# Down products of a mixture-of-experts stage in three rounded passes, from rows made in place in four PSUM banks

## What was changed

All seventeen down products are made in three rounded passes; their weights come with those of gate and up and are split with them. GpSimd now scales the silu rows by the routing weights (`scaled`), VectorE multiplies them by the up product in place, in the up product's PSUM bank, and ScalarE rounds and VectorE subtracts from that bank; so a bank is free once its row is split, there are four of them in the order `UP_BANK`, and the down product runs three steps behind. The bank that routing had is the fourth; routing and the turned output share one. The parts of the transposed input `x1T` have two buffers, used in turn, and the loop handles two batches in one pass. The first norm is applied by ScalarE as scale and offset (GpSimd makes the offset) and not by VectorE; the statistics and the last norm are spread over several steps. The router's sigmoid is taken from a tanh and not from an exponential and a reciprocal.

```diff
-UP_RING = 3
+UP_BANKS = 4
+UP_BANK = [0, 1, 2, 3, 0, 1, 2, 3, 0, 1, 2, 0, 3, 1, 0, 2, 3]
...
-        self.ps_up = [c.ps_bank[LAST_BANK["first up", 0]], c.ps_k[2], c.ps_bank[2]]
+        self.ps_up = [c.ps_bank[LAST_BANK["first up", 0]], c.ps_k[2], c.ps_bank[2], c.ps_sum]
...
+def take_offset(pool, r, b):
+    pool.wait_ge(r.scale_ready[0], b + 1)
+    pool.tensor_tensor(r.centre[:], r.moments[:, 0, :, 0], r.scale[:, 0, :], ALU.mult).then_inc(r.centre_ready, 1)
+    pool.wait_ge(r.centre_ready, b)
+    pool.tensor_tensor(r.offset[:], r.centre[:], r.minus_one[:], ALU.mult).then_inc(r.offset_ready, 1)
+
+def apply_scale(act, r, stream, b):
...
+    for t in range(TILES):
+        last = act.activation(r.x1[:, t, :], stream_tile(stream, b)(t), ACT.Identity,
+                              bias=r.offset[:, t:t + 1], scale=r.scale[:, 0, t:t + 1])
+    last.then_inc(r.x1_ready, 1)
...
-    act.activation(r.decay[:].rearrange("p t e -> p (t e)"), src[:, 0:TILES * EXPERTS], ACT.Exp,
-                   scale=-1.0).then_inc(r.decayed, 1)
+    act.activation(r.tanh[:].rearrange("p t e -> p (t e)"), src[:, 0:TILES * EXPERTS], ACT.Tanh,
+                   scale=0.5).then_inc(r.tanh_ready, 1)
...
-    LAG = 4
-    RING = 6
+    LAG = 3
...
-        LN_IN, TURN_X1, COPY_X1T, GATE, ROUTE, TURN_COMBINE, COPY_COMBINE = 1, 5, 5, 6, 7, 14, 14
-        COPY_Y, TURN_Y, SUM_Y, LN_OUT = 3, 5, 6, 13
+        IN_STATS, IN_MOMENTS, IN_SCALE, IN_NORM = 0, 1, 2, 4
+        TURN_X1, COPY_X1T, GATE, SELECT, TURN_COMBINE, COPY_COMBINE = 6, 6, 7, (8, 9, 11), 12, 12
+        SPLIT_X1T = 14
+        COPY_Y, TURN_Y, SUM_Y, Y_STATS, Y_MOMENTS, Y_NORM = 2, 3, 3, 6, 7, (12, 13)
...
# GpSimd
-                        pool.wait_ge(gated_done, NETS * b + s + 1)
+                        pool.wait_ge(silu_done, NETS * b + s + 1)
...
-                        pool.tensor_tensor(hidden[:, s % RING, :], gated[:, s % UP_RING, :], r.weights[:, e, :],
-                                           ALU.mult).then_inc(hidden_done, 1)
+                        pool.tensor_tensor(scaled[:, UP_BANK[s], :], silu[:, UP_BANK[s], :], r.weights[:, e, :],
+                                           ALU.mult).then_inc(scaled_done, 1)
...
# ScalarE
-                act.copy(hidden_high[:, j % SPLIT_RING, :], hidden[:, n % RING, :]).then_inc(hidden_highs, 1)
+                act.copy(hidden_high[:, n % SPLIT_RING, :], ps_up[UP_BANK[n]][:]).then_inc(hidden_highs, 1)
...
# VectorE
             def split_hidden(b, n):
...
-                dve.tensor_tensor(hidden_low[:, j % SPLIT_RING, :], hidden[:, n % RING, :],
-                                  hidden_high[:, j % SPLIT_RING, :].bitcast(F32), ALU.subtract
+                dve.tensor_tensor(hidden_low[:, n % SPLIT_RING, :], ps_up[UP_BANK[n]][:],
+                                  hidden_high[:, n % SPLIT_RING, :].bitcast(F32), ALU.subtract
                                   ).then_inc(hidden_split, 1)
...
-                dve.tensor_tensor(dst, silu[:, s % UP_RING, :], ps_up[s % UP_RING][:], ALU.mult).then_inc(gated_done, 1)
+            def weigh_up(b, n):
+                if n == 0:
+                    dve.wait_ge(silu_done, NETS * b + 1)
+                    src = silu[:, 0, :]
+                else:
+                    dve.wait_ge(scaled_done, EXPERTS * b + n)
+                    src = scaled[:, UP_BANK[n], :]
+                dve.wait_ge(up_ready, NETS * b + n + 1)
+                dve.tensor_tensor(ps_up[UP_BANK[n]][:], src, ps_up[UP_BANK[n]][:], ALU.mult
+                                  ).then_inc(hidden_done, 1)
...
+                    if s > 0:
+                        weigh_up(b, s - 1)
+                    if s > 1:
+                        split_hidden(b, s - 2)
+                    elif s == 0 and not first:
+                        split_hidden(b - 1, LAST)
...
# TensorE
-                    pe.wait_ge(gated_done, NETS * (b + db) + n + 1)
+                    pe.wait_ge(hidden_split, NETS * (b + db) + n + 1)
                 low_weights(1, ps_u)
                 high_weights(1, ps_u, r.x1T_high, False)
...
-                pe.matmul(ps_y[:], nets_down[:, n, :], hidden[:, n % RING, :],
-                          start=n == 0, stop=n == LAST).then_inc(down_done, 1)
+                high, low = hidden_high[:, n % SPLIT_RING, :], hidden_low[:, n % SPLIT_RING, :]
+                pe.wait_ge(hidden_highs, NETS * b + n + 1)
+                pe.matmul(ps_y[:], nets_low[:, n, 2, :], high, start=n == 0, stop=False)
+                pe.matmul(ps_y[:], nets_high[:, n, 2, :], high, start=False, stop=False)
+                pe.wait_ge(hidden_split, NETS * b + n + 1)
+                pe.matmul(ps_y[:], nets_high[:, n, 2, :], low, start=False, stop=n == LAST).then_inc(down_done, 1)
```

More of the change, by code:

```diff
@@ L136 @@
 NETS = EXPERTS + 1
-SPLITS = EXPERTS // 2
-SPLIT_RING = 4
+NET = 3
+SPLIT_RING = 6
 ROUTE_SCALE = 2.826
@@ L187, in build @@
         f = FirstNet(nc, whole, c)
[L188 to L191, removed]
+        attend = attention(nc, whole, r, c, f, stream, nets_high, nets_low, ident,
+                           x_tiles, xT, w_qkv, w_unit, w_nets, gate_wT, expert_bias, q_rows, k_rows)
+        feed = feed_forward(nc, whole, r, c, f, stream, nets_high, nets_low, ident, out_tiles)
         block = whole.enter_context(nc.Block())
@@ L376, in add_context, with take_stats, join_stats @@
                        ALU.add).then_inc(c.added, 1)
-def take_moments(dve, r, tile, i):
-    for t in range(TILES):
+def take_stats(dve, r, tile, i, tiles=range(TILES)):
+    for t in tiles:
         dve.bn_stats(r.stats[:, i, t, :], tile(t))
+def join_stats(dve, r, i):
     dve.drain()
@@ L396, in take_scale, with normalise, normalise_stream @@
                        ).then_inc(r.scale_ready[i], 1)
-def normalise(dve, r, dst, tile, b, i, done):
+def take_offset(pool, r, b):
[4 more added lines that the diff above has]
+def apply_scale(act, r, stream, b):
+    act.wait_ge(r.offset_ready, b)
+    act.wait_ge(r.x1_turned, b)
+    act.wait_ge(r.x1_kept, b)
+    for t in range(TILES):
+        last = act.activation(r.x1[:, t, :], stream_tile(stream, b)(t), ACT.Identity,
+                              bias=r.offset[:, t:t + 1], scale=r.scale[:, 0, t:t + 1])
+    last.then_inc(r.x1_ready, 1)
+def normalise(dve, r, dst, tile, b, i, done, tiles=range(TILES)):
     dve.wait_ge(r.scale_ready[i], b + 1)
-    for t in range(TILES):
+    for t in tiles:
         last = dve.tensor_scalar(dst[:, t, :], tile(t), r.moments[:, i, t, 0:1], r.scale[:, i, t:t + 1],
                                  ALU.subtract, ALU.mult)
-    last.then_inc(done, 1)
+    if TILES - 1 in tiles:
+        last.then_inc(done, 1)
 def stream_tile(stream, b):
     return lambda t: stream[:, bass.ds(b * TILES + t, 1), :].rearrange("p o d -> p (o d)")
-def normalise_stream(dve, r, stream, b, first):
-    if not first:
+def normalise_stream(dve, r, stream, b, first, tiles=range(TILES)):
+    if not first and 0 in tiles:
         dve.wait_ge(r.x1_turned, b)
         dve.wait_ge(r.x1_kept, b)
-    normalise(dve, r, r.x1, stream_tile(stream, b), b, 0, r.x1_ready)
+    normalise(dve, r, r.x1, stream_tile(stream, b), b, 0, r.x1_ready, tiles)
 def keep_x1(pool, r, stream, b):
@@ L896, in body @@
                                 act.wait_ge(r.x1T_ready, 1)
-                                round_x1T(act, r)
+                                round_x1T(act, r, 0)
                             if i == GATE_AFTER and last:
-                                decay_gates(act, r, small_bank(last, "gate", 0), 0)
+                                halve_tanh(act, r, small_bank(last, "gate", 0), 0)
                             if i == LAST_COMBINE_AFTER and last:
@@ L1185, in before, with bank_before @@
         return (0, n) if n >= 0 else (-1, n + STEPS)
-    def splits(s):
-        n = s - 2
-        return n > 0 and n % 2 == 1
+    def bank_before(s):
+        n = s - 1
+        while UP_BANK[n] != UP_BANK[s]:
+            n -= 1
+        return (0, n) if n >= 0 else (-1, n + NETS)
     with ExitStack() as ctx:
@@ L1285, in round_hidden, with body @@
             def round_hidden(b, n, first):
[L1286 to L1291, removed]
-                act.copy(hidden_high[:, j % SPLIT_RING, :], hidden[:, n % RING, :]).then_inc(hidden_highs, 1)
-            def body(b, first=False, last=False):
+                act.wait_ge(hidden_done, NETS * b + n + 1)
+                db, m = before(n, SPLIT_RING)
+                if not (first and db < 0):
+                    act.wait_ge(down_done, NETS * (b + db) + m + 1)
+                act.copy(hidden_high[:, n % SPLIT_RING, :], ps_up[UP_BANK[n]][:]).then_inc(hidden_highs, 1)
+            def body(b, half, first=False, last=False):
                 for s in range(STEPS):
+                    if s == COPY_Y and not first:
+                        copy_y(b - 1)
                     if s <= LAST:
@@ L1311, in body @@
                         stage_context(act, c, 2 * BATCHES - 1, c.ps_turned, True)
```

(110 more changed lines are left out.)

176 lines of the change are left out of this document (62 added, 114 removed).

## What the kernel has to compute

```python
x = _layernorm(x + attention(x, w_qkv))
gates = einsum('bsd,ed->bse', x, gate_w)
scores = sigmoid(gates)
_, inds = top_k(scores + expert_bias, 8)
selected = take_along_axis(scores, inds, axis=-1)
selected = selected / selected.sum(-1, keepdims=True) * 2.826
combine = einsum('bske,bsk->bse', one_hot(inds, 16), selected)
hg = einsum('bsd,eid->bsei', x, w_gate)
hu = einsum('bsd,eid->bsei', x, w_up)
h = silu(hg) * hu
y = einsum('bsed,bse->bsd', einsum('bsei,edi->bsed', h, w_down), combine)
y = y + shared_down(silu(shared_gate(x)) * shared_up(x))
out = _layernorm(x + y)
```

## The kernel as it stood

| | |
|---|---|
| median of 3 runs | 691.87 us (691.37 to 692.74) |
| span of the profiled execution | 690.9 us |
| TensorE busy | 670.3 us (97%) |
| VectorE busy | 577.2 us (84%) |
| ScalarE busy | 450.8 us (65%) |
| GpSimd busy | 359.9 us (52%) |
| chain that ended last, by engine | TensorE 84%, VectorE 9%, issue 2%, GpSimd 2%, ScalarE 2% |

### One profiled run, no edit

How to read it: one execution, slowest core, us unless ns; L and a number is a source line. 1 busy time by engine, 2 the same in 40 slices (tenths; PEclk the granted TensorE clock), 3 DMA queues, 4 the chain that set the end, 5 groups by cost and what they waited for, 6 DMA issues and landing times.

```text
span 690.9 us, 13789 instructions
## 1 busy us (share of the span) xinstructions
PE 670.3 (97%) x3632; PEld 373.6 (54%) x3632; DVE 577.2 (84%) x1109; ACT 450.8 (65%) x860; POOL 359.9 (52%) x405
## 2 busy tenths in 40 slices
PE   7899999999999999999999999999999999999995
PEld 3333343443433443334335777777777777777773
DVE  7979999999999999999954777978788797978564
ACT  2277888888889898888897545445454545445431
POOL 3042533526335253344335867766766867766673
PEclk8579999999999999999999999999999999999998
DMA  5344242423324142251305041140606032150601
GB/s 166 105 155 139 93 157 67 142 69 102 114 84 133 61 137 79 84 161 32 113 3 225 21 197 50 56 205 0 260 0 259 1 144 116 37 222 0 261 0 31
DMA packets 33368, 73.98 MB, mean 107 GB/s; under 512 B 3616, under 2 KB 13088, under 8 KB 29120
## 3 DMA queue, kind: packets, MB, share of 16 engines
q1 hardware_dynamic: 32528, 71.46, 29.5%
q0 software_dynamic: 816, 2.23, 1.1%
HBM read 57.69 MB, written 15.47 MB: 106 GB/s over the span
## 4 chain that ended last, share of the span: by engine, by line
PE 84%; DVE 9%; issue 2%; POOL 2%; ACT 2%; DVEq 0%; POOLq 0%; ACTq 0%
PE ps_sum L1021 16%; PE ps_bank L1001 11%; PE ps_bank L1420 10%; PE ps_k L1454 9%; DVE maxima L921 8%; PE ps_k L1420 7%; PE ps_bank L1417 5%; PE ps_k L1008 5%; PE ps_k L1417 4%; PE ps_turned L1001 4%; PE ps_k L1450 2%; PE ps_k L1447 2%; PE ps_k L1448 2%; PE ps_turned L1049 1%; PE ps_bank L1049 1%
## 5 line engine op out<-in xcount | busy, mean ns | idle before, releaser
L875 ACT ACTIVATE probs<-ps_k 128x512 f32<-128x512 f32 x500 | 265.6, 604 | 46.1 <-PE ps_k L1008 43.3
L921 DVE TENSOR_REDUCE maxima<-ps_bank 128x1 f32<-128x512 f32 x384 | 245.5, 682 | 19.5 <-PE ps_bank L1001 13.1
L1262 POOL TENSOR_TENSOR hidden<-gated,weights 128x512 f32<-128x512 f32 x128 | 188.3, 1488 | 92.7 <-DVE gated L1371 82.3
L1008 PE MATMUL ps_k<-q_aug,k_aug 32*128 32x512 f32 x500 | 161.7, 491 | 0.6
L1001 PE MATMUL ps_bank<-k_aug,q_aug 32*128 32x512 f32 x384 | 138.2, 499 | 6.2 <-DVE maxima L921 4.7
L1021 PE MATMUL ps_sum<-probs,v_ones 128*32 128x512 f32 x1024 | 138.2, 612 | 0.3 <-ACT probs L875 0.3
L1001 PEld LDWEIGHTS ps_bank<-k_aug,q_aug 32*128 32x128 f32 x384 | 57.3, 191 | 108.9 <-DVE maxima L921 84.2
L732 POOL TENSOR_TENSOR shift<-shift_raw,ones 16x128 fp32r<-16x128 f32 x31 | 13.9, 447 | 186.4 <-ACT shift_raw L840 186.4
L1307 ACT ACTIVATE silu<-ps_k 128x512 f32<-128x512 f32 x64 | 38.3, 598 | 80.8 <-PE ps_k L1420 80.6
L921 DVE TENSOR_REDUCE maxima<-ps_turned 128x1 f32<-128x512 f32 x128 | 86.9, 679 | 2.2 <-PE ps_bank L1001 1.9
L1371 DVE TENSOR_TENSOR gated<-silu,ps_bank 128x512 f32<-128x512 f32 x80 | 53.6, 683 | 30.2 <-PE ps_bank L1420 16.5
(11 more groups left out here) (150 smaller groups left out, 939.9 us busy)
## 6 DMA issues: line engine op xcount, KB each, us to landing
weights<-combine_rows SPq DMA_DIRECT2D x32, 1024.0 KB, 7.8
k_aug<-k_rows SPq DMA_DIRECT2D x31, 256.0 KB, 2.6
q_aug<-q_rows SPq DMA_DIRECT2D x31, 256.0 KB, 3.0
q_rows<-qk_high SPq DMA_DIRECT2D x16, 256.0 KB, 2.9
k_rows<-qk_high SPq DMA_DIRECT2D x16, 256.0 KB, 3.1
net_raw<-w_nets POOLq DMA_DIRECT2D x17, 128.0 KB, 2.4
xT_sb<-xT SPq DMA_DIRECT2D x8, 256.0 KB, 2.9
q_rows<-qk_low SPq DMA_DIRECT2D x8, 256.0 KB, 3.0
```

Of the source, the lines that this page charges most:

```text
L875: act.activation(probs[:, t, h, :], score_slot(i, last)[:], ACT.Exp, scale=ATT_SCALE).then_inc(exp_done, 1)
L921: dve.tensor_reduce(maxima[:, parity, TILES * h + t:TILES * h + t + 1], bank("q", (i - UNIT * AHEAD) % SCORES)[:], AX_X, ALU.max).then_inc ...
L1008: return pe.matmul(score_slot(i, last)[:], k_aug[rows, g, t * P:(t + 1) * P], q_aug[rows, g, :], start=True, stop=True).then_inc(scores_k, 1)
L1262: pool.tensor_tensor(hidden[:, s % RING, :], gated[:, s % UP_RING, :], r.weights[:, e, :], ALU.mult).then_inc(hidden_done, 1)
```

## Measured

The kernel now needs 0.53% more time.

The changed kernel takes 696.16 us (median of 10 runs, 693.2 to 698.88) where the kernel before takes 691.95 us (10 runs beside them): a ratio of 1.0053, with a 95% interval of 1.0037 to 1.0069. It is slower by half a per cent. The profiled execution has a span of 695.1 us, against 690.9 before.

What follows compares the result with a forecast made beforehand. TensorE was taken as the bound of the feed-forward stage. From 691.9 us, 12.2 us of shorter down products were subtracted and 2.8 us of waits and longer last chain added, giving 682.5 us, between 679 and 690.

Steps and rivals of the forecast that it cites:

- A down product falls from 0.86 to 0.69 us, and 72 of them give 12 us: TensorE, feed-forward stage: nine more down products per batch over 8 batches go from float32 to three rounded passes, saving 12 us.
- The load of the other engines fits: Feed-forward stage: added work falls on engines with room; VectorE stays near 31 us, GpSimd gets two tiny operations.
- the 0.69 us assumed: VectorE: each in-place product and each subtraction takes 0.69 us, the price of an operation with one operand in PSUM.
- the version that was named as the strongest way to a slower kernel: VectorE's subtraction keeps 1.16 us with a PSUM operand, VectorE becomes the bound, near 697 us; slower had chance 0.15.
- The waits cost 0.3 us per batch: TensorE waits now and then for rows behind side work on GpSimd or VectorE: 0.3 us per batch, 2.5 us.
- the longer chain of the last row: At the kernel's end, the last row's longer way before its down product takes back 0.3 us.
- Three steps of lag: A row's way of about 5 us before its down product was set against three steps of about 2.1 us each.

## Looking back

### Why the prediction was wrong

**Main cause.** Here a row is the hidden row of one of the seventeen nets of a batch, rows 0 to 16, and a gap is the time between two starts of TensorE beyond the usual one (0.23 us for a rounded pass). The changed kernel is slower because TensorE waits for rows, 2.08 us per batch in gaps over 0.13 us, and the largest share of that is one wait of ScalarE, which the change moved ahead of the silu of row 15: the wait for the landed store of the previous batch's result. With this wait alone moved to the end of the batch the kernel took 689.94 us, not 696.16 us, a ratio to the kernel before of 0.9958 (0.9939 to 0.9977) in place of 1.0053 (1.0037 to 1.0069); the period of a batch fell from 39.91 to 38.99 us and the large gaps from 2.08 to 1.09 us. That single wait turned a small gain into a loss. It is not the whole miss: 6.2 of the 13.7 us between the forecast of 682.5 us and the result are shown to be its doing; the others lie in the waits that stay without it, which the end of this section names.

**A down product falls from 0.86 to 0.69 us, and 72 of them give 12 us.** The first half was right: the passes run at 0.23 us each. The second half holds only while TensorE doesn't wait. Before the change a batch took 39.02 us, with no large gap; without new waits it would take 39.02 - 9 x 0.17 = 37.5 us, and as changed it takes 39.91 us. With the store wait later, the scaling of x1 in halves and the down product four steps behind again it takes 38.24 us (687.17 us in all), half of the way from 39.02 to 37.5 us.

**The load of the other engines fits.** It was right. Over a whole batch (447.02 to 486.05 us before, 488.50 to 528.42 us after) VectorE was busy for 32.4 us and is for 29.8 us, GpSimd for 27.2 and 24.5 us, ScalarE for 19.2 and 23.0 us. The subtraction takes 0.68 us from PSUM, close to the 0.69 us assumed, not the 1.16 us of the version that was named as the strongest way to a slower kernel; the kernel became slower on another way. (The sum of that version does not come out either: 11.6 + 19.7 us and a little over 7 are some 38.3 us, less than the 39.02 us that a batch took, and so no reason for 697 us.)

The reading behind the 0.69 us, that it is the price of an operand in PSUM, was half of the truth. Before the change, of the 48 subtractions from 430 to 660 us, the 13 that overlapped GpSimd's products by at most 0.53 us in the profile took 675 to 687 ns with both operands in SBUF, the other 35 took 1022 to 1566 ns. GpSimd's product took 1266 to 1297 ns with none of these subtractions beside it and 1288 to 1740 ns with one. After the change they take 676 to 693 ns and 1269 to 1313 ns, side by side or not. The Trainium skill, "GPSIMD Engine Reference", section "1. Specifications", says that GpSimd and VectorE share their SBUF interfaces and contend when a VectorE instruction has two SBUF inputs. The traces agree: with the second SBUF input gone, the subtraction fell from 1157 to 684 ns in the mean and GpSimd's product from 1496 to 1292 ns.

**The waits cost 0.3 us per batch.** This is the step that failed. Large gaps alone were 2.08 us per batch, and all that was lost against 37.5 us was 2.4 us. The prediction took the row's way through ScalarE, GpSimd, VectorE and both of ScalarE and VectorE again (about 5 us) against three steps (about 6 us) and allowed a little for side work ahead of a row on GpSimd or VectorE, as if delays were averaged. The way itself was no longer than that: the last row of the last batch took 4.1 us from its gate product (681.63 us) to the end of its subtraction (685.70 us). But delays aren't averaged: every engine takes its queue in order, and a delay of 1.35 us on ScalarE, where the prediction looked for none, reached TensorE as a wait of 1.1 us, by way of GpSimd and VectorE. Row 14, which TensorE waited for, was rounded by 525.70 us, but its subtraction began at 527.34 us, as it stood in VectorE's queue behind the late product of row 15. The load of these engines says nothing of that. It could have been read from the change: the last norm writes its result in steps 12 and 13, the rounding of x1T moves from the last step to step 14, and the wait for the store stands in front of it; the trace before shows that wait with 0.4 us per batch when three more steps lay between. A smaller term was too small as well: the longer chain of the last row was to cost 0.3 us, and TensorE waited 1.0 us there.

**Three steps of lag.** That the lag of the down product fell from four steps to three while the way grew longer was seen, but its price was not. With four steps and nothing else changed the kernel took 689.4 us (ratio 0.9948, 0.9921 to 0.9974): about the same as moving the store wait gave. The two remedies take away the same gap, the one before the last pass of row 14's down product. So the loss needed both, the wait and the lag of three.

**What is left open.** With the store wait later the period is 38.99 us, no better than before the change: in the inner batches the remaining gaps still take all that the passes saved. Of the 1.3 us that the profiled execution gained, 1.1 us lie in the last batch (47.65 us from its first pass to the end, 48.76 before). The gap of 0.5 to 0.6 us at step 11 (an up bank that is used again after three steps, while VectorE does routing in steps 8 and 9) stayed in all of the runs that kept VectorE's order of work; that moving the routing would close it was only argued. ScalarE's scaling of x1 in one block of 1.65 us was not its cause: in two halves the gap stayed at 0.5 to 0.6 us, and the 0.2 to 0.4 us before the router's product went instead. Of the smaller gaps, 0.5 to 0.8 us per batch against 0.4 us before the change, most have a place: behind each turn or router product the second pass starts 0.31 to 0.32 us after the first, not 0.23 us, and behind large gaps 0.33 to 0.34 us, so that such a gap costs another 0.1 us.

### What to carry to other kernels

When an in-order chain through several engines feeds the bottleneck, its slack is the number that matters, and it has to be compared with the longest single thing that stands ahead of a row in any of these queues, a wait above all, not with the mean load. When a piece of side work is moved to an earlier step, look at every wait that moves with it and at what was issued just before: a wait for a store belongs as late as the reuse that it protects allows. A first remedy is to move the wait or to add a step of lag; changing the order of two operations of one engine can cost more than it saves (here 7 us more): VectorE then waited for ScalarE's rounding nearly every time, 0.58 us in the mean, with the next row behind it.

### What the runs showed of the hardware

The time of a VectorE operation on 128x512 elements depended on where its operands lay and on what GpSimd did: with both in SBUF a subtraction took 675 to 687 ns when it overlapped GpSimd's products by at most 0.53 us and 1022 to 1566 ns when by more (1157 ns in the mean), with one in PSUM 684 ns in either case, and 695 ns with a PSUM bank both read and written in place. Writing in place cost 11 ns.

With the subtraction put first, TensorE waited 1.2 us before a router's product, ran on, and some 2 us later fell to half the granted clock, 1.2 GHz of 2.4 GHz, for 3 us (passes 0.43 us apart, not 0.23 us); this came in three of five batches. With the kernel as changed, gaps of 1.1 us before the last pass of row 14 left the granted clock at 1.00, and so did gaps of 1.0 to 1.2 us before the same router's product in the kernel that had the store wait moved as well. What made the difference is not shown.
